# Layer normalisation moved from VectorE to ScalarE, with fewer whole pieces and a later wait for the constants

**Trace summary.** The page is one execution under the profiler, slowest core; times in us unless marked ns, Lnnn a source line. Parts: engine busy times, 40 slices in busy tenths (PEclk is TensorE's granted clock), DMA queues, the critical chain, the costliest instruction groups (busy, mean ns, idle before and its releaser), DMA issues.

```text
span 1783.5 us, 18139 instructions
## 1 busy us (share of the span) xinstructions
PE 1544.6 (87%) x6052; PEld 1118.1 (63%) x6052; DVE 1320.1 (74%) x1334; ACT 761.9 (43%) x579; POOL 216.8 (12%) x221
## 2 busy tenths in 40 slices
PE   0279989979887976879889899999999899999997
PEld 0134446757665764656656688887777676667775
DVE  3786626749999999747764787678787788866776
ACT  0000005624444443624322566566665566553453
POOL 0000000000000000777875000000000000000000
PEclk9979989989989999889899899999999999999999
DMA  8769766730000101879878799799978799688992
GB/s 343 317 268 366 255 227 260 280 144 1 12 24 12 35 24 59 313 277 379 307 276 331 286 381 366 273 374 358 361 307 333 295 362 355 266 337 314 370 377 100
DMA packets 76126, 460.43 MB, mean 258 GB/s; under 512 B 10032, under 2 KB 15152, under 8 KB 25392
## 3 DMA queue, kind: packets, MB, share of 16 engines
q1 hardware_dynamic: 57024, 415.26, 60.2%
q10 hardware_dynamic: 14960, 36.18, 5.4%
q0 software_dynamic: 4096, 8.40, 1.4%
HBM read 436.73 MB, written 10.49 MB: 251 GB/s over the span
## 4 chain that ended last, share of the span: by engine, by line
PE 48%; DVE 19%; issue 10%; POOL 10%; ACT 3%; DMA 2%; DVEq 0%; POOLq 0%; ACTq 0%
PE ps L1089 19%; PE ps L1095 10%; POOL gathered L380 9%; DVE top_v L999 8%; PE ps L1114 6%; PE ps L1080 5%; DVE top_i L1001 4%; PE ps L1042 2%; DVE low L686 2%; ACT high L411 1%; PE ps L1123 1%; DMA gathered<-scaled_rows,ids 1%; PE ps L1054 1%; PE ps L1036 1%; DVE low L681 1%
## 5 line engine op out<-in xcount | busy, mean ns | idle before, releaser
L686 DVE TENSOR_TENSOR low<-raw,high 128x2048 fp32r<-128x2048 f32 x242 | 544.9, 2289 | 150.0 <-ACT high L411 146.6
L411 ACT ACTIVATE high<-raw 128x2048 fp32r<-128x2048 f32 x242 | 454.7, 1909 | 182.5 <-PE ps L1095 119.0
L1089 PE MATMUL ps<-high,xh 128*128 128x512 f32 x1032 | 338.7, 410 | 33.8 <-ACT high L411 17.5
L1089 PE MATMUL ps<-high,xl 128*128 128x512 f32 x1032 | 323.2, 395 | 0.0
L1095 PE MATMUL ps<-low,xh 128*128 128x512 f32 x1032 | 279.2, 393 | 1.9 <-DVE low L686 1.9
L1089 PEld LDWEIGHTS ps<-high,xh 128*128 128x128 f32 x1032 | 195.1, 192 | 88.5 <-issue 30.9
L1080 PE MATMUL ps<-raw,xh 128*128 128x512 f32 x496 | 220.7, 596 | 4.0 <-ACT scores L619 4.0
L1089 PEld LDWEIGHTS ps<-high,xl 128*128 128x128 f32 x1032 | 197.3, 191 | 42.2
L1095 PEld LDWEIGHTS ps<-low,xh 128*128 128x128 f32 x1032 | 195.5, 190 | 44.6 <-DVE low L686 3.7
L619 ACT ACTIVATE scores<-ps 128x1024 f32<-128x1024 f32 x128 | 122.3, 1028 | 143.1 <-DVE top_i L1001 102.3
L380 POOL DMA_INDIRECT gathered<-scaled_rows,ids x128 | 176.6, 1380 | 47.5 <-issue 34.1
(11 more groups left out here) (169 smaller groups left out, 1156.1 us busy)
## 6 DMA issues: line engine op xcount, KB each, us to landing
raw<-at SPq DMA_DIRECT2D x396, 1024.0 KB, 5.6
xh<-t ACTq DMA_DIRECT2D x24, 512.0 KB, 4.0
xr<-x_in ACTq DMA_DIRECT2D x12, 512.0 KB, 4.7
x_after<-t ACTq DMA_DIRECT2D x12, 512.0 KB, 5.2
xr<-x_after ACTq DMA_DIRECT2D x12, 512.0 KB, 6.4
scaled_rows<-t ACTq DMA_DIRECT2D x4, 512.0 KB, 3.3
gathered<-scaled_rows,ids POOLq DMA_INDIRECT x128, 5.6
out<-t ACTq DMA_DIRECT2D x4, 512.0 KB, 6.0
```

Of the source, the lines that this page charges most:

```text
L411: act.activation(high[:, q % HI], raw[:, slot_of(s, q)], ACT.Copy).then_inc(hi_ready, 1)
L686: TT(low[:, slot], raw[:, slot], high[:, q % HI].bitcast(F32), ALU.subtract).then_inc(lo_ready, 1)
L1089: mm(acc(p, i * BANK, BANK), x_part[:, at_tile + j, :], chunk(high[:, q % HI, j], i), start=(q, j) == (0, 0) and x_part is xh[b], stop=False)
```

**Old kernel.**

| what | value |
|---|---|
| time, median of 3 runs | 1782.91 us (1780.8 to 1785.13) |
| profiled execution: its time / its span | 1785.34 us / 1783.5 us |
| busy, share of the span: TensorE (PE) | 1544.6 us, 87% |
| VectorE (DVE) | 1320.1 us, 74% |
| ScalarE (ACT) | 761.9 us, 43% |
| mean granted TensorE clock | 0.949 |
| HBM read | 436.73 MB |
| `low<-raw,high` (L686, DVE) | 242 times, 2289 ns each |
| `high<-raw` (L411, ACT) | 242 times, 1909 ns each |
| whole pieces' products (L1080, PE) | 496 records, 220.7 us busy |

**Task.**

```python
def _layernorm(x, axis=-1, eps=1e-05):
    m = jnp.mean(x, axis=axis, keepdims=True)
    v = jnp.var(x, axis=axis, keepdims=True)
    return (x - m) / jnp.sqrt(v + eps)

x = _layernorm(x + _L0_gnn_ref(x, adj, ...))  # k-nearest neighbours of smoothed x, then lap_mul(S + A, x) @ W2 + b2
x = _layernorm(x + _L1_gnn_ref(x, adj, ...))  # relu(A @ (relu(A @ (x @ W1) + b1) @ W2) + b2)
x = _layernorm(x + _L2_gnn_ref(x, adj, ...))  # hyperbolic: tanh, artanh and norms around A @ x'
x = _layernorm(x + _L3_gnn_ref(x, adj, ...))  # d[:, None] * (adj + eye) * d @ (x @ weight)
```

**Change tried.** Four edits: the scaling of the normalisation is done on ScalarE as `Identity(scale * x + shift)`, for which VectorE forms the shift as minus the mean times the reciprocal of the root; the lists of whole pieces of the last three stages lose two entries each, and the list for NORMED's first panel two, with the later one of HYPER's two that are left now at piece 9; VectorE's wait for the constants, and the small subtraction behind it, come after the row sums; the waits on TensorE follow.

```diff
-WHOLE = {KNN: (4, 5, 6, 10, 11), GCN1: (), GCN2: (4, 5, 8, 11), HYPER: (4, 5, 8, 11), NORMED: (6, 7, 8)}
-WHOLE_FIRST = {KNN: (0, 1, 4, 5), GCN1: (5, 6, 7, 9), GCN2: (), HYPER: (5, 8), NORMED: (4, 6, 9, 10)}
+WHOLE = {KNN: (4, 5, 6, 10, 11), GCN1: (), GCN2: (4, 11), HYPER: (4, 9), NORMED: (7,)}
+WHOLE_FIRST = {KNN: (0, 1, 4, 5), GCN1: (5, 6, 7, 9), GCN2: (), HYPER: (5, 8), NORMED: (6, 9)}
...
 # ScalarE, in finish(), at KNN q 9, GCN2 q 5, HYPER q 10, NORMED q 8
                         root(s, p)
+                        normalise(s, p, t1)
...
+            def normalise(s, p, src):
+
+                act.wait_ge(flag(f"shift_up{s}"), p + 1)
+                act.wait_ge(x_stored[s], 16 + 16 * p)
+                if s == KNN:
+                    act.wait_ge(flag("knn_acc"), p + 1)
+                for k in range(KT):
+                    last = act.activation(rows(t2[:, :])[:, k, :], rows(src[:, :])[:, k, :], ACT.Identity,
+                                          bias=c[:, 13, k:k + 1], scale=c[:, 15, k:k + 1])
+                    if k < KT - 1:
+                        last.then_inc(flag(f"y_part{s}"), 1)
+                act.wait_ge(flag(f"y_part{s}"), (KT - 1) * (p + 1))
+                last.then_inc(flag(f"y_up{s}"), 1)
...
 # VectorE, at its start
-            dve.wait_ge(consts_up, 5)
-            dve.wait_ge(consts_in, 16 * 11)
-            TT(w2_less[:, :], w["w2"][:, :], w2_last[:, :], ALU.subtract).then_inc(consts_up, 1)
...
 # VectorE, normalise()
                 ch.link(dve.reciprocal(c[:, 15, :], c[:, 14, :]))
                 ch.end()
-
-                dve.wait_ge(x_stored[s], 16 + 16 * p)
-                if s == KNN:
-                    dve.wait_ge(flag("knn_acc"), p + 1)
-                for k in range(KT):
-                    last = TS(rows(t2[:, :])[:, k, :], rows(src[:, :])[:, k, :], mv[:, k, 0:1], c[:, 15, k:k + 1],
-                              ALU.subtract, ALU.mult)
-                    if k < KT - 1:
-                        last.then_inc(flag(f"y_part{s}"), 1)
-                dve.wait_ge(flag(f"y_part{s}"), (KT - 1) * (p + 1))
-                last.then_inc(flag(f"y_up{s}"), 1)
+                STT(c[:, 13, :], mv[:, :, 0], -1.0, c[:, 15, :], ALU.mult, ALU.mult).then_inc(flag(f"shift_up{s}"), 1)
...
 # VectorE, after the last finish(SUMS, 3, 3)
+            dve.wait_ge(consts_in, 16 * 11)
+            TT(w2_less[:, :], w["w2"][:, :], w2_last[:, :], ALU.subtract).then_inc(flag("w2_less_up"), 1)
...
 # TensorE, HYPER q 2
+                        pe.wait_ge(flag("w2_less_up"), 1)
...
 # TensorE, after the row sums of panel 0
-                    pe.wait_ge(consts_up, 6)
+                    pe.wait_ge(consts_up, 5)
```

**Estimate beforehand.** The prediction took TensorE to bound the last three stages. It summed 14.4 us from split pieces plus 3 us at the start, less 5 us for VectorE and DMA limits, to about 12 us: 1771 us, between 1758 and 1786.

**Effect.** New time over old: 1.0117, so slower.

| | before | changed |
|---|---|---|
| time, median | 1781.86 us (1778.4 to 1785.13, 4 runs) | 1802.8 us (1799.16 to 1805.51, 4 runs) |
| ratio to before, 95% interval | 1 | 1.0117 (1.009 to 1.0143) |
| profiled execution: time / span | 1785.34 / 1783.5 us | 1805.51 / 1803.7 us |
| mean granted TensorE clock | 0.949 | 0.944 |

The account below looks back on a forecast made before the run.

Parts of the forecast that it names:

- 5 us of loss to two limits: VectorE coming near its limit in HYPER and DMA having little room in GCN2 take 5 us of the gain.
- The start gains 3 us.: At the start, VectorE no longer waits until 26.10 us for constants; loads held back by eight full buffers come earlier: 3 us.
- 20 x 0.72 = 14.4 us: In GCN2, HYPER and NORMED, 20 whole pieces become split, each 0.72 us cheaper on TensorE: 14.4 us gained.
- the 2.1 us a panel that leave VectorE: VectorE loses eight tensor_scalars a panel, 2.1 us, but gains two remainders (low parts) of 2.29 us.
- The other side: ScalarE's normalisation ahead of high parts leaves TensorE dry 1.5 us in 16 panels: 24 us lost, 1790 us; slower had chance 0.12.

**Why the prediction was wrong.**

The prediction was 1771 us, about 12 us faster. Measured were 1802.8 us, 20.9 us slower than before.

**The main cause.** The scaling of the normalisation went from VectorE (busy for 74% of the span) to ScalarE (43%), but ScalarE runs in program order and also makes the high parts (the rounded halves of split pieces) that TensorE needs next. With the scaling there, ScalarE must wait for a reciprocal and a shift that VectorE makes in *its* order, and the shorter lists of whole pieces had put a low part (the other half, a subtraction of 2.29 us) into just that stretch in two of the three stages. In a NORMED panel ScalarE's next high part began 5.72 us after the root instead of 0.12 us, TensorE waited 4.12 us for it, and its granted clock had a mean of 0.58 over 4 us behind the wait. Shown by taking it away: with the reciprocal and the shift ahead of that low part, and nothing else altered, the kernel took 1786.52 us, 16.3 less (15.1 if each is taken from the kernel before of its own timing). A panel of GCN2 came down by 1.8 us, of NORMED by 3.0, and of HYPER, where a low part stood in that stretch with the old lists too, by 2.1.

The parts were also measured one at a time. Against the kernel before (1780.69 us) the later wait for the constants gave 12.6 us; on top of it (1768.07 us) the shorter lists alone cost 6.2 us and the normalisation on ScalarE alone 11.3 us; the 17.2 us that are left of the change's time appear only when these two meet (22.1 us of loss in all, against this timing of the kernel before). The prediction's sum had 3 us of gain for the first, 14.4 us of gain for the second, nothing for the third and the fourth, and 5 us of loss to two limits.

Point by point:

- *The start gains 3 us.* The wait was rightly seen to hold back the start, and its worth was put too low: the later wait alone gave 12.6 us. The prediction counted only the loads that eight full buffers held back. But what lies behind the row sums of panel 0 waits for VectorE's end of them: started at 26.31 us, VectorE ended them at 63.5 us; started at 6.12 us, it kept up with the loads, and TensorE's sum of them moved from 63.77 to 49.73 us. In the first 230 us before, the loads' queue waited 122.1 us for TensorE's products and 82.8 us for its sequencer to free a buffer, so the loads follow TensorE there.
- *TensorE bounds the last stages, so 20 pieces split instead of whole give 20 x 0.72 = 14.4 us.* This is one of the two steps that failed. The price of a piece on TensorE was read rightly, and where nothing kept TensorE waiting it was paid: with the high parts made ahead of the normalisation, NORMED's panels took 48.1 us instead of 49.3. But a whole piece was also work that TensorE could do without the other two engines, and several of them stood where these are held up, at the end of the panel before. With the shorter lists and the normalisation on VectorE, GCN2's panels gained 1.0 us, but HYPER's grew from 52.2 to 54.2 us, as TensorE waited 3.01 us for the low part of piece 11, which had been whole; in all the kernel lost 6.2 us.
- *The normalisation on ScalarE stands in the sum only by the 2.1 us a panel that leave VectorE.* This is the other step that failed: the sum put nothing for the time on ScalarE and for what it holds back there. The eight operations came back as 3.19 us on ScalarE, 480 ns each, ahead of the high parts, and the move alone cost the kernel 11.3 us. The Trainium skill, "ScalarE: Activation LUTs", section "What ACT_TABLE_LOAD costs", gives 186 ns and 0.833 ns an element, 93 ns more for each operand that is a pointer, and an overlap of 93 ns back to back. For 128 elements and two pointers an estimate from that page is 479 ns, or 3.2 us for eight, and this trace agrees. Loads of ScalarE's function tables are no part of the loss: the traces of all eight kernels have 50 of them.
- *5 us are lost as VectorE and DMA come near their limits.* The wrong limit. After the change VectorE was busy for 51.07 us of a HYPER stretch of 60 (52.70 before) and DMA for a share of 0.69 (0.77 before). Changes of order that took no work from any engine moved the time from 1802.8 to 1784.18, 1786.52 and 1818.31 us.
- *The other side: TensorE runs dry for 1.5 us in each of 16 panels, 1790 us.* This named the right mechanism, ScalarE's order and the further round trip to VectorE, at about a third of the wait that the trace shows in NORMED and HYPER (4.1 us) and without the low part inside the round trip or the clock behind the wait. Its chance, 0.12, was small for what the trace before showed: ScalarE went from root to high part in 0.12 us, with TensorE only 4.3 us from the end of its whole pieces.

What stays open: how the 11.3 us of the normalisation on ScalarE with the old lists divide between its length and its remaining wait was not tried. The profiled execution of the kernel with the shift ahead of the low part (1790.3 us, 3.8 above its median) reached GCN2 5 us later than the change did. All of it arises between the last eviction of KNN and the first of GCN1, 40.6 us apart against 35.3, where TensorE waits 5.77 us for something that the trace does not name. The kernel before waits 5.88 us there and the change does not; ahead of there the edit touches KNN's normalisation alone, and whether it brought the wait back was not tried.

**What to carry to other kernels.**

An engine's idle time is room for work only as far as nothing behind that work in its order is awaited: before moving an operation to an idle engine, read what that engine does next, who needs it, and what the operation itself must wait for on the other engine, with all that stands ahead of it there. Work that an engine can do without the others (here the whole pieces) can be worth more at the places where the others are held up than its own price says, so cheaper work in its place has to be priced at that place and not by the mean. Two parts of a change that are small alone can meet in one wait; run each alone and both together before judging either.

**What the runs showed that was not expected.**

- A panel's normalisation costs more on ScalarE than on VectorE: eight operations of 128 x 128 in 3.19 us against 2.14 us.
- This wait of TensorE cost more than itself: behind the 4.12 us at 1710.95 us the granted clock had a mean of 0.58 from 1711 to 1715 us, and a group of two products took 0.95 to 1.05 us there against 0.62 us at the full level. Behind the wait of 3.01 us at 1535.10 us, with the shorter lists and the normalisation on VectorE, the granted clock stayed at 1.00.
- Making VectorE's low parts earlier, which took nearly all of TensorE's waits for them away (20.1 to 1.4 us), made the kernel 34.1 us slower, since ScalarE's wait for the shift grew from 14.0 to 53.0 us.
